# Asking for the changed-over mask of layer 3 ahead of the split parts in the sync queue

### What is the reference?

```python
s = jnp.einsum('bqhd,bkhd->bhqk', q, k) * scale
s = jnp.where(mask, s, jnp.finfo(s.dtype).min)      # layer 3 alone
a = jax.nn.softmax(s, axis=-1)
...
x = _L0_xcond_ref(x, ...)
x = _L1_xcond_ref(x, ...)
x = _L2_xcond_ref(x, ...)
x = _L3_xcond_ref(x, ..., mask_BxS2_bf1, mask_SxS_bk0)
```

### Which lines change?

The two transfers of `swapped_mask()` are issued in front of `parts_to_dram`, `load_stacks` and `m_rows` of the same body instead of behind them.

```diff
                 if body.get("R") in ((1, 0), (2, 0)):
                     layer_rows(body["R"][0] + 1)
+                if body.get("R") == (2, 0):
+                    swapped_mask()
                 if "H" in body and body["H"][0] in FULL:
                     parts_to_dram(*body["H"])
                     load_stacks(*body["H"])
                 if "Y" in body and body["Y"][0] in FULL:
                     m_rows(*body["Y"])
-                if body.get("R") == (2, 0):
-                    swapped_mask()
```

### What does the profiler show before the change?

One profiled execution on the slowest core, in us unless ns is written; L12 is line 12 of the kernel. 1 busy time (PEld: TensorE's weight loads), 2 busy tenths in 40 slices (PEclk: granted clock), 3 DMA queues, 4 the chain that ended last, 5 costly groups with the idle time before them and its releaser, 6 DMA issues.

```text
span 1774.6 us, 26479 instructions
## 1 busy us (share of the span) xinstructions
PE 1469.2 (83%) x9534; PEld 616.8 (35%) x9534; DVE 1165.3 (66%) x3998; ACT 810.1 (46%) x1018; POOL 409.7 (23%) x525
## 2 busy tenths in 40 slices
PE   4877899898877687877788896989989899899976
PEld 3112233233535454444333232323233333323343
DVE  5977777544348676797688765867676675664141
ACT  0043446564236364343564552645544454456613
POOL 2001111112125646144145110131211212101020
PEclk9568899899989797686887896998989899899988
DMA  6202020000000002001001102020010202000000
GB/s 224 56 3 56 1 56 1 3 1 1 10 1 30 1 2 54 1 1 54 3 1 46 44 2 61 1 56 1 23 34 1 56 1 55 2 1 9 7 7 6
DMA packets 23529, 43.23 MB, mean 24 GB/s; under 512 B 5915, under 2 KB 16219, under 8 KB 23016
## 3 DMA queue, kind: packets, MB, share of 16 engines
q1 hardware_dynamic: 22824, 36.43, 7.5%
q10 hardware_dynamic: 576, 5.11, 0.7%
HBM read 30.44 MB, written 11.08 MB: 23 GB/s over the span
## 4 chain that ended last, share of the span: by engine, by line
PE 46%; DVE 26%; ACT 8%; DMA 6%; issue 5%; SPq 5%; POOL 4%; another core or an unknown queue 0%; DVEq 0%; ACTq 0%; POOLq 0%
PE ps L868 7%; DVE mx L1677 7%; PE ps L848 4%; PE ps L1046 3%; SPq L579 3%; PE ps L1033 3%; PE ps L756 3%; PE ps L957 3%; PE ps L856 3%; ACT ptc L1220 3%; PE ps L915 2%; DVE cmx L1699 2%; DVE ps L1674 2%; ACT pt L1121 2%; PE ps L882 2%
## 5 line engine op out<-in xcount | busy, mean ns | idle before, releaser
L1121 ACT ACTIVATE pt<-ps 128x1024 f32<-128x1024 f32 x384 | 384.9, 1022 | 418.6 <-PE ps L848 256.9
L1677 DVE TENSOR_REDUCE mx<-ps 128x1 f32<-128x512 f32 x512 | 322.8, 681 | 109.8 <-PE ps L756 109.2
L756 PE MATMUL ps<-kstack,qstack 48*128 48x512 bf16 x768 | 230.6, 443 | 58.7 <-DVE mx L1677 31.1
L1674 DVE CUSTOM_DVE_ANT_0 ps<-ps,smask 128x512 f32<-128x512 f32 x256 | 171.4, 713 | 84.0 <-PE ps L756 83.7
L868 PE MATMUL ps<-pt,vs 128*18 128x512 f32 x1536 | 218.1, 642 | 2.1 <-ACT pt L1121 2.1
L848 PE MATMUL ps<-qstack,kstack 51*128 51x512 bf16 x768 | 170.5, 418 | 53.6 <-DMA qstack<-m_parts 32.5
L756 PEld LDWEIGHTS ps<-kstack,qstack 48*128 48x128 bf16 x768 | 52.4, 96 | 279.5 <-issue 120.4
L1699 DVE TENSOR_REDUCE cmx<-ps 128x8 f32<-128x616 f32 x96 | 76.2, 796 | 81.9 <-PE ps L915 40.9
L957 PE MATMUL ps<-e,kwide 64*77 64x512 f32 x384 | 94.9, 609 | 3.7 <-ACT ptc L1220 2.5
L848 PEld LDWEIGHTS ps<-qstack,kstack 51*128 51x128 bf16 x768 | 38.1, 95 | 167.3 <-issue 50.5
L1033 PE MATMUL ps<-gact,w 128*128 128x512 f32 x160 | 85.3, 660 | 10.0 <-DVE wmx L1699 3.5
(11 more groups left out here) (255 smaller groups left out, 2461.6 us busy)
## 6 DMA issues: line engine op xcount, KB each, us to landing
qk_parts<-split SPq DMA_DIRECT2D x72, 128.0 KB, 2.4
qstack<-qk_parts SPq DMA_DIRECT2D x48, 96.0 KB
kstack<-qk_parts SPq DMA_DIRECT2D x48, 96.0 KB
qstack<-qk_parts SPq DMA_DIRECT2D x48, 64.0 KB
kstack<-qk_parts SPq DMA_DIRECT2D x48, 64.0 KB
w<-in_w ACTq DMA_DIRECT2D x1, 1856.0 KB, 10.3
w<-in_w ACTq DMA_DIRECT2D x1, 1728.0 KB, 14.1
qstack<-qk_parts SPq DMA_DIRECT2D x48, 32.0 KB
```

The source lines that it names most:

```text
L756: pe.matmul(take(*key)[:, :], qstack[r:r + STACK_Q, j * N + t * P:j * N + (t + 1) * P], kstack[r:r + STACK_Q, j * N:(j + 1) * N], start=Tr ...
L1121: act.activation(pt[:, o_p:o_p + 2 * N], bank_of(*key)[:, :], ACT.Exp, scale=SCALE)\
L1674: dve.tensor_tensor_reduce(bank[:, :], bank[:, :], smask[:, t * N:(t + 1) * N], 1.0, TAKEN, ALU.add, ALU.max, m1).then_inc(*emptied(*key))
L1677: dve.tensor_reduce(m1, bank[:, :], AX_X, ALU.max).then_inc(*emptied(*key))
```

### What were the times without the change?

| what | value |
|---|---|
| median of three runs | 1774.54 us |
| profiled execution: its own time | 1776.37 us |
| profiled execution: its span | 1774.6 us |
| TensorE (PE) busy | 1469.2 us, 83% |
| VectorE (DVE) busy | 1165.3 us, 66% |
| ScalarE (ACT) busy | 810.1 us, 46% |
| GpSimd (POOL) busy | 409.7 us, 23% |
| mean granted TensorE clock | 0.867 of full |
| chain that ended last, by engine | PE 46%, DVE 26%, ACT 8%, DMA 6%, issue 5%, SPq 5%, POOL 4% |

### Did it help?

Change in run time: -0.38%.

| | before | after |
|---|---|---|
| median | 1773.78 us (14 runs) | 1764.90 us (14 runs) |
| lowest to highest | 1766.74 to 1778.45 | 1760.44 to 1773.56 |
| ratio, 95% interval | 1 | 0.9962 [0.9946, 0.9979] |
| profiled execution, span | 1774.6 us | 1761.8 us |
| TensorE busy | 1469.2 us | 1464.4 us |

The kernel is faster by 8.9 us by the medians and by 6.7 us by the ratio, with an interval of 3.7 to 9.6 us (0.0038, 0.0021 and 0.0054 of 1773.78); the ratio is not that of the two medians, so the two differ. Every engine but the sync queue has the same instructions in the same order.

What follows compares the result with a forecast made beforehand. Where the change acts, the prediction took a chain of transfers, not an engine, to bound the kernel. Removing a 7.7 us wait plus 2 us of clock gave 9.7 us, from 1774.5 to about 1765 us, range 1757 to 1772.

Steps and rivals of the forecast that it cites:

- The wait of 7.70 us vanishes whole: VectorE at the mask conversions before the gate: its 7.70 us wait for the changed-over mask goes, conversions starting at 1079.7.
- Some 30 us of slack in the sync queue, and no part delayed: Sync queue, from layer 1's last residual (1028.49) to the first split part (1063.33): moved requests fit, delaying no part.
- The m rows land 3.5 us before the attention needs them: Attention behind the gate: m rows land at 1084.07, its first product would come at 1087.6, so no new wait.
- A shorter idle keeps more of the clock, worth 2 us: TensorE behind the gate: idle of 3.9 instead of 11.6 us may keep more granted clock; counted as 2 us.
- its cap of 3 us: TensorE behind the long idle: full speed would halve 5.93 busy us, a gain of at most 3 us there.
- The sum of 7.7 + 2 us: Whole kernel: the mask wait and the clock gain together give 9.7 us, from 1774.5 to about 1765.
- the clock term: TensorE behind the gate: a shorter idle may keep a higher granted clock, counted as 2 us.
- the first term: VectorE ahead of the gate: removing its wait for the changed-over mask gains 7.7 us.
- The way to no gain: Later in the kernel: the 7.7 us are given back at other transfers and clock drops; time ends at 1777.

### Why the prediction came out as it did

The main cause of the measured outcome is one wait. VectorE's in-order stream stood still for 7.70 us for the changed-over mask, a transfer that the sync queue asked for only after it had seen another one, the rows of maxima (m rows), land. The gate behind it held TensorE for 11.59 us. With the request moved, the wait is 0 and TensorE's idle is 3.81 us, 7.78 us less, and the measured gain is 8.9 us by the medians and 6.7 by the ratio, with an interval of 3.7 to 9.6 us. The removed wait lies inside it. Runs back it from both sides. With the request left where it was and only the use of the mask moved one unit later, the kernel took 1764.85 us, as against 1764.90 for the change. With the mask in sixteen pieces it took 1777.42 us with the requests late, where the wait was 11.28 us, and 1765.79 us with them early, where there was none.

Point by point:

- The wait of 7.70 us vanishes whole: right. The first conversion, L1842, starts with no idle ahead of it.
- Some 30 us of slack in the sync queue, and no part delayed: right. The requests went out at 1023.88 and landed within 2.5 to 2.7 us of being issued; the first part followed at 1058.74. From the first part to the end of the maxima there are 16.4 us before and 16.3 after. With the mask in sixteen requests at that place, 5.39 us of the queue, the time was 1765.79 us, so they cost nothing that could be measured either. Before the change the mask was asked for at 1084.07, right when the m rows had landed, though it had nothing to do with them. The Trainium skill, "DMA: Bandwidth & Descriptors", section "Anatomy of one DMA — SWDGE (gpsimd) path", says that DMA engines do not wait on semaphores and that such a wait is held by the sequencer that issues the transfer. It says so of DMA engines in general, within a section on transfers that GpSimd issues; the trace agrees for the sync queue: the m rows landed at 1084.06 and the next request went out at 1084.07.
- The m rows land 3.5 us before the attention needs them, so no new wait takes the place of the old one: right. From L882, TensorE's first product behind the gate, to the attention's first product there were 3.75 us in both traces, with no wait for the m rows in the list of waits after the change. The margin is real but thin: with both conversions moved from in front of the gate to behind the output projection, that wait appeared, with 1.30 us.
- A shorter idle keeps more of the clock, worth 2 us: this step failed. It measured nothing: from the start of L882 to the end there were 683.04 us before and 682.61 after, so in this pair of traces the clock and everything else behind the idle give 0.4 us together. In the kernel before, the clock fell to 0.50 at 1081.5, 1.5 us into the idle, and stayed there for 27 us; in the changed one it fell at 1079.0, 3.6 us into the idle, just ahead of L882, and stayed for 17 us. The 10 us that were saved lay in TensorE's idle. Behind L882 there were 17 us at the low clock in both:

The windows of the kernel before (columns: us, busy us of PE, PEld, DVE, ACT, POOL, PEclk, DMA share, GB/s):

```profile
1079.97:1081.50 1.53, 0.00 (x1) 0.00 (x0) 0.00 (x0) 0.00 (x0) 0.00 (x0) 0.99 0.17 32
1081.50:1091.53 10.03, 0.00 (x0) 0.00 (x0) 4.10 (x4) 0.00 (x0) 0.05 (x1) 0.50 0.11 32
1091.53:1108.70 17.17, 15.31 (x61) 7.25 (x62) 13.23 (x32) 4.09 (x4) 3.93 (x6) 0.50 0.01 1
```

And of the changed one:

```profile
1075.38:1079.00 3.62, 0.01 (x2) 0.00 (x0) 3.59 (x4) 0.00 (x0) 0.00 (x0) 1.00 0.13 29
1079.00:1096.05 17.05, 15.04 (x60) 6.98 (x61) 13.24 (x33) 4.09 (x4) 3.98 (x6) 0.50 0.00 1
```

TensorE is busy 15.31 us at half speed in the one and 15.04 in the other. The error of the step was to take a stretch of 0.50 behind an idle as a price that shrinks with the idle; where the clock falls and rises had to be read. The window that the step rested on was the first 7.47 us of 17.17 us at 0.50, so its cap of 3 us was not a cap for the whole stretch either.

- The sum of 7.7 + 2 us gave 1765, and 1764.90 was measured. That agreement to 0.1 us is luck and no evidence for the clock term: the first term alone gives about 1767, and the interval of the gain holds both. The medians happened to lie 1.1 us further apart than TensorE's idle fell; the ratio puts the gain at 6.7 us, 1.1 us below it.
- The way to no gain, that the 7.7 us are given back later, did not come about: from the end of the row maxima to the end of the kernel there are 694.9 us before and 686.8 after, 8.1 less. And from where the clock is back at full speed, TensorE having the same work left, the two kernels take the same time to the end (the first window is of before, the second of after):

```profile
1108.70:1774.60 665.90, 587.64 (x3873) 229.29 (x3872) 397.05 (x1105) 325.54 (x343) 111.36 (x141) 0.93 0.07 17
1096.05:1761.80 665.75, 587.69 (x3874) 229.08 (x3873) 397.21 (x1106) 325.57 (x343) 111.34 (x141) 0.93 0.07 17
```

### What carries over to other kernels?

In an in-order queue the price of a request is set by the wait in front of it, so look for transfers that stand behind a semaphore wait which they do not need, and for the first in-order reader whose idle ends with them. Here the wait was worth its full length, as its reader released the busiest engine and no other wait stepped in. Read what would end that engine's idle next to know this; here TensorE had 3.75 us of other work before it needed the m rows. The use can be moved as well as the request; both gave the same time here. Moving VectorE work itself, as opposed to a wait, gained nothing: with 3.5 us of conversions taken from in front of the gate, 3.43 us of TensorE's idle came back where they now stood, and 1.30 us for the m rows.

### What did the runs show of the hardware?

- The clock also fell without a long idle. With the conversions moved behind the gate, TensorE was busy 6.62 of the 8.00 us up to the fall, its longest idle before it waited for the m rows was 0.42 us, and the fall came about 0.5 us into that wait of 1.30 us; the clock went to 0.50 at about 1076.6 all the same and stayed for 13.7 us, in which TensorE was busy 12.48 us. The Trainium skill, "TensorE: Matmul & The Clock Gate", section "What's actually happening", has the clock at one of two levels, by how busy TensorE has been. The trace agrees on the two levels: in windows of half a microsecond the clock is 1.00 or 0.50, that is 2.4 or 1.2 GHz, but for the windows in which it changes. What in the work of this stretch made it fall is not shown by these runs.
- The low stretch at this one place was 14, 14, 17, 17, 27 and 27 us long in six kernels, and it did not follow the length of the idle evenly: an idle of 0.4 and one of 2.7 us gave 14, two of 3.8 gave 17, and those of 11.6 and 15.2 gave 27.
- The sync queue took 0.59 us for a request of 64 rows of 2048 bytes and 0.33 us for one of 8 rows (1.18 us for two and 5.35 us for sixteen).
- Executions of nearly the same program reach the same point up to 13 us apart (1072.4 to 1085.8 us in the six profiled ones). The spread goes with the granted clock: of the 35 executions of the kernel before, the slowest (1783.86 us) had a mean of 0.864 and the fastest (1760.85 us) one of 0.880. The spans of a single pair of traces, 12.8 us apart here, say little of a change of 8; the stretch around the change says it.
